# Moving the context's keys and values of a fused decoder kernel into its first attention, and reordering the wide attention's side work

## The chip, the cores and the metric

One core of a Trainium2 chip runs the whole program. The metric is device time in microseconds (us) of one execution; the time is the median of three timed runs. A core has a matrix engine (TensorE, PE in the profile, with its weight load PEld), a vector engine (VectorE, DVE), an activation engine (ScalarE, ACT), a general engine (GpSimd, POOL) and a sync engine that issues transfers (SyncE, SP). Matrix products land in PSUM (eight banks of 128 x 512 fp32); everything else lies in SBUF.

## What is computed

Two decoder layers on x of shape (2, 512, 256) with a context of shape (2, 1024, 256). Cut to what matters here:

```python
x = x + yat_attention(ln(x), L0_attn)                 # 16 heads of 16, scores (1+d)^2 / (1.1-d)
x = x + softmax_attention(ln(x), ctx, L0_xattn)       # 16 heads of 16, K = ctx @ Wk + bk, V = ctx @ Wv + bv
x = x + shared_and_top2_experts(ln(x), L0_ffn)
x = x + local_rope_attention(ln(x), L1_attn)
x = x + wide_attention(ln(x), ctx, L1_xattn)          # 8 heads of 64: K = ctx @ Wk, V = ctx @ Wv
x = x + hashed_experts(x, L1_ffn)
```

The context is an input, so its keys and values (256 columns in the second attention, 512 in the wide one) depend on nothing that the layers compute.

## The kernel before

The six parts run one after another as stages; all engines meet between two stages. `attention16` builds each of the first, second and fourth parts from four stages: `stage_norm` (layer norm, transposes, split of the weights), `stage_project`, `stage_attend`, `stage_out`. `attention_wide` has `stage_norm` and `stage_wide`. Tile names carry the stage: yan, yap, yaa, yao for the first attention, xan, xap, xaa, xao for the second, cn and c for the wide one. fp32 operands are kept as a high part and a low rest (`Pair`), and `matmul3` makes one product of three; the 16-wide heads use three bf16 parts in one stack of rows (`qst`, `kst`), which goes through device memory (`q_dram`, `k_dram`, `load_stacks`).

Within a stage each engine has its program written out, and semaphores tie them. In `stage_attend` a unit is one (head, two key tiles) step of 128 x 1024 scores. In the first attention ("yat") a unit is: two score products into one of three PSUM pairs (`scores`), two ACT passes (`reciprocals`, L770 and L773), one DVE pass (`weights`, L840); the weighted sums (`pv`, L734) follow six units later. Its groups of eight units end in `sums_before` (DVE), `sums` (ACT) and `sums_after` (DVE). It holds two accumulators and no side work; its eight output tiles are made in `stage_out`, and SP fills the experts' slots with blanks (`blank_slots`) from there. The second attention ("cross") interleaves side tasks (maxima, output tiles) through a ring of three PSUM banks.

`stage_wide` works on eight pairs of heads with eight units each. In a unit PE makes four score products (L1108, L1109), ACT one exponential (L1180), PE the weighted sum of two units earlier (`pv`, L1122), and POOL adds the unit's weights into `total` (L1051). Side tasks are listed by `side_tasks(p, i)`: PE puts them between the pieces of a unit, DVE and ACT do them after the unit's own work, in this order. Before, a pair does the next pair's 16 maxima in units 0 to 4, q and the two halves of k of the pair after it in units 4, 5 and 6 (PE product, ACT copy of the high part L1162 and its twin L1168, DVE rest L1207), v in units 5 and 7, `copy_acc` on DVE at unit 2 (L1237; the next pair's first weighted sum waits for it), and `divide` behind unit 4 (L1244 to L1246).

## Time and profile before

| | us |
|---|---|
| timed runs (median of 3) | 1479.8 (1477.38 to 1480.79) |
| the profiled execution | 1477.16, span 1475.4 |
| first attention: norm and projection, attention, output | 75, 157, 17 |
| second attention: norm and projection, attention, output | 46, 231, 10 |
| top-2 experts; local attention | 232; 171 |
| wide attention: norm, its front, its 64 units, its end | 15, 39, 234, 22 |
| hashed experts | 226 |

Stage lengths are read from the first instructions of the stages on the timeline. A row of a timeline has start, length, engine, line, operation, output <- inputs, count, and in brackets the idle time before it and what ended it. A row of the windows view has the stretch, its length, and for PE, PEld, DVE, ACT and POOL the busy time and the instruction count, then the granted TensorE clock as a share of 2.4 GHz, the busy share of the transfer engines and GB/s. A row of groups has the shapes, the count, busy time and mean of one in ns, and the idle time before.

### The profile page before, as it was taken

Reading aid. Unit: us, or ns where it says so; the run is one execution under the profiler, and the core shown is the slowest. Engines: PE = TensorE matmul, PEld = TensorE weight load, DVE = VectorE, ACT = ScalarE, POOL = GpSimd, SP = SyncE. Lnnn points to the kernel's source line nnn. Section 1 sums busy time; section 2 is a strip of 40 time slices with the busy share of each in tenths; the row PEclk is TensorE's granted clock in tenths of the full one; section 3 lists DMA queues with packets and bytes.
Section 4 is the critical chain, followed back from the end, with each engine's and each line's share of the span. In section 5 each row is a group of like instructions: output and inputs, shape, how many; then the busy total and the mean of one; then the engine's idle time right before and its main releaser. Section 6 shows DMA issues by size and latency. Waiting matters only on the chain. (4 is left out here: it accounts for less than half of the span.)

```text
span 1475.4 us, 21396 instructions
## 1 busy us (share of the span) xinstructions
PE 1182.9 (80%) x7228; PEld 769.2 (52%) x7228; DVE 939.0 (64%) x1751; ACT 717.6 (49%) x990; POOL 448.0 (30%) x386
## 2 busy tenths in 40 slices
PE   5467776889999959788838498479999996199995
PEld 4400014722233249788827376355555543189995
DVE  6657775599998345576657585366787663465664
ACT  3299992516665823343413154335555442454541
POOL 2320000361121225211444334216555464530014
PEclk9765558859999979999968699679999998599998
DMA  4341701441210013433240530100000000552324
GB/s 131 106 105 37 173 0 35 162 97 33 66 33 1 1 53 95 133 109 87 83 140 19 154 88 2 58 0 1 1 1 1 1 1 9 163 162 87 108 91 147
DMA packets 94793, 102.21 MB, mean 69 GB/s; under 512 B 16097, under 2 KB 84594, under 8 KB 93922
## 3 DMA queue, kind: packets, MB, share of 16 engines
q1 hardware_dynamic: 85762, 81.93, 19.9%
q0 software_dynamic: 4752, 13.09, 2.6%
q10 hardware_dynamic: 4176, 5.82, 1.4%
q8 instruction: 64, 1.05, 0.3%
q14 instruction: 39, 0.32, 0.1%
HBM read 72.47 MB, written 28.21 MB: 68 GB/s over the span
## 5 line engine op out<-in xcount | busy, mean ns | idle before, releaser
L763 ACT ACTIVATE xaa_probs<-xaa_sc 128x1024 f32<-128x1024 f32 x128 | 125.7, 1021 | 86.0 <-PE xaa_sc L707 85.9
L825 DVE TENSOR_REDUCE xaa_mx<-xaa_side 128x1 f32<-128x512 f32 x256 | 158.3, 681 | 12.5 <-PE xaa_side L685 12.0
L1051 POOL TENSOR_TENSOR c_total<-c_total,c_probs 128x1024 f32<-128x1024 f32 x48 | 117.3, 2444 | 73.4 <-ACT c_probs L1180 72.1
L840 DVE SCALAR_TENSOR_TENSOR yaa_probs<-yaa_sc,yaa_lnb 128x1024 f32<-128x1024 f32 x64 | 78.1, 1224 | 55.0 <-ACT yaa_lnb L773 55.0
L685 PE MATMUL xaa_side<-xa_kst,xa_qst 96*128 96x512 bf16 x256 | 106.5, 420 | 6.9 <-DVE xaa_mx L825 4.4
L1180 ACT ACTIVATE c_probs<-c_sc 128x1024 f32<-128x1024 f32 x64 | 65.6, 1024 | 95.0 <-PE c_sc L1109 94.6
L707 PE MATMUL yaa_sc<-ya_qst,ya_kst 96*128 96x512 bf16 x128 | 59.3, 565 | 50.6 <-DVE yaa_probs L840 38.0
L1214 DVE TENSOR_REDUCE c_mx<-c_side 128x1 f32<-128x512 f32 x128 | 83.7, 687 | 22.1 <-PE c_side L1077 22.0
L707 PE MATMUL xaa_sc<-xa_qst,xa_kst 98*128 98x512 bf16 x256 | 94.9, 388 | 1.6 <-ACT xaa_probs L763 1.3
L773 ACT ACTIVATE yaa_lnb<-yaa_lnb,yat_peak 128x1024 f32<-128x1024 f32 x64 | 73.5, 1149 | 2.1
L707 PEld LDWEIGHTS yaa_sc<-ya_qst,ya_kst 96*128 96x128 bf16 x128 | 8.5, 108 | 121.8 <-DVE yaa_probs L840 90.3
L770 ACT ACTIVATE yaa_lnb<-yaa_sc,yat_one 128x1024 f32<-128x1024 f32 x64 | 70.2, 1096 | 0.6 <-PE yaa_sc L707 0.6
L1122 PE MATMUL c_acc<-c_probs,c_v 128*64 128x512 f32 x256 | 68.6, 616 | 0.2
L734 PE MATMUL xaa_acc<-xaa_probs,xa_vaug 128*32 128x512 f32 x512 | 68.0, 604 | 0.4 <-ACT xaa_probs L763 0.4
L1925 POOL TENSOR_TENSOR f_cell_l<-f_raw,f_cell_h 128x768 fp32r<-128x768 f32 x18 | 33.0, 1834 | 114.9 <-ACT f_cell_h L2104 114.9
L1969 PE MATMUL f_up<-f_cell_h,f_xs_h 128*128 x184 | 54.7, 297 | 11.7 <-POOL f_cell_l L1925 11.4
L707 PEld LDWEIGHTS xaa_sc<-xa_qst,xa_kst 98*128 98x128 bf16 x256 | 23.9, 99 | 73.4 <-ACT xaa_probs L763 45.2
L2111 ACT ACTIVATE f_act_t<-f_up 128x256 f32<-128x256 f32 x64 | 24.0, 376 | 78.1 <-PE f_up L1971 78.1
L643 POOL TENSOR_TENSOR xaa_den<-xaa_den,xaa_rec 128x512 f32<-128x512 f32 x8 | 10.2, 1270 | 167.9 <-ACT xaa_rec L780 167.9
L1077 PE MATMUL c_side<-c_k,c_q 128*128 128x512 f32 x128 | 54.8, 463 | 7.5 <-DVE c_k L1207 7.4
L1659 ACT ACTIVATE g_h<-g_up 128x512 f32<-128x512 f32 x44 | 26.2, 595 | 71.1 <-PE g_up L1558 71.1
L1505 POOL DMA_INDIRECT g_back<-g_work,g_ids x22 | 21.2, 966 | 124.5 <-DVE g_work L1774 119.9
(568 smaller groups left out, 3665.5 us busy)
## 6 DMA issues: line engine op xcount, KB each, us to landing
g_raw<-in_L_ffn_W SPq DMA_DIRECT2D x64, 256.0 KB, 3.4
f_raw<-in_L_ffn_w_gate SPq DMA_DIRECT2D x32, 128.0 KB, 2.3
f_raw<-in_L_ffn_w_up SPq DMA_DIRECT2D x32, 128.0 KB, 2.4
f_raw<-in_L_ffn_w_down SPq DMA_DIRECT2D x32, 128.0 KB, 2.4
xa_k_parts<-xap_kc SPq DMA_DIRECT2D x4, 768.0 KB, 3.7
xn<-f_sorted ACTq DMA_DIRECT2D x23, 130.0 KB, 2.1
f_sorted<-blank SPq DMA_DIRECT2D x1, 2944.0 KB, 12.4
g_rows<-g_sorted POOLq DMA_DIRECT2D x22, 130.0 KB, 2.4
```

The costliest lines, as they stand in the source:

```text
L685: last = nc.tensor.matmul(ps[:, :], qst[0:ROWS, h, qt * P:(qt + 1) * P], kst[0:ROWS, h, half * 512:(half + 1) * 512], start=True, stop=True)
L707: last = nc.tensor.matmul(ps[:, half * 512:(half + 1) * 512], kst[0:rows, h, kt * P:(kt + 1) * P], qst[0:rows, h, :], start=True, stop=True)
L734: last = nc.tensor.matmul(out[VW * j:VW * (j + 1), :], m.vaug[:, b * kt_n + kt, 4 * g + j, :], probs[:, (4 * quad + j) % PR, i * 512:(i + ...
L763: nc.scalar.activation(probs[:, u % PR, 0:cols], sc[u % NS][:, 0:cols], ACT.Exp, scale=float(D) ** -0.5).then_inc(probs_ready, 1)
L770: nc.scalar.activation(lnb[:, u % 3, :], sc[u % NS][:, :], ACT.Ln, bias=R.yat_one[:, 0:1], scale=-1.0)\
L773: nc.scalar.activation(lnb[:, u % 3, :], lnb[:, u % 3, :], ACT.Exp, bias=R.yat_peak[:, 0:1], scale=-1.0).then_inc(rec_done, 1)
L825: ins = nc.vector.tensor_reduce(out=out[:, i // 2 % 4, i // 8, i % 2:i % 2 + 1], in_=ps[:, :], op=ALU.max, axis=AX.X)
L840: nc.vector.scalar_tensor_tensor(out=probs[:, u % PR, :], in0=sc[u % NS][:, :], scalar=3.0 + YAT_EPS, in1=lnb[:, u % 3, :], op0=ALU.add, o ...
L1051: nc.gpsimd.tensor_tensor(out, probs[:, (u - 1) % PR, :] if kt == 1 else out, probs[:, u % PR, :], ALU.add).then_inc(summed, 1)
L1122: last = nc.tensor.matmul(acc[D1 * j:D1 * (j + 1), :], v[:, p // 2 % 2, kt, at:at + D1], probs[:, u % PR, j * 512:(j + 1) * 512], start=kt ...
L1180: nc.scalar.activation(probs[:, u % PR, :], sc[u % 2][:, :], ACT.Exp, scale=float(D1) ** -0.5)\
L1214: last = nc.vector.tensor_reduce(out=mx[:, p % 2, i // 8, i // 2 % 4, i % 2:i % 2 + 1], in_=ps[:, :], op=ALU.max, axis=AX.X)
```

## The change

Five things are done together.

1. The first projection (yap) also loads the wide attention's Wk and Wv and the second attention's Wk and bk. Once its own products have been made, ACT and POOL split them into `R.xnT` (which is free then) and `m.wk_cross`.
2. The first attention gets 40 side tasks of six products each through one PSUM bank (one accumulator is left instead of two): eight "parts" (the second attention's keys, taken apart in three bf16 parts by DVE and POOL), 16 "keys" and 16 "values" of the wide attention (one DVE copy each), all stored to device memory. Four of its output tiles are made there as well. Its `sums_after` goes to POOL, and `blank_slots` goes to the second attention.
3. The second attention neither loads and splits Wk nor projects k; SP loads the stacks of its keys at the start of the projection.
4. The wide attention neither loads, splits nor multiplies Wk and Wv: keys and values are loaded, two pairs at a time. DVE's rest of k now takes both inputs from SBUF (`kraw`, `k1`).
5. In `stage_wide` the maxima form one stream (two a unit, three units ahead of the next pair), q and k of two pairs later stand at units 0, 1 and 2, and `divide` is cut in two, behind units 5 and 7.

```diff
@@ stage_project, ACT and POOL, kind == "yat"
+                    act.wait_ge(later_in, 16 * (3 + KE))
+                    act.wait_ge(v_mm, n_v)
+                    nc.scalar.activation(R.xnT.hi[:, :, :], wide_full[:, :, :], ACT.Copy).then_inc(later_high, 1)
...
+                if kind == "yat":
+                    pool.wait_ge(later_high, 1)
+                    nc.gpsimd.tensor_tensor(R.xnT.lo[:, :, :], wide_full[:, :, :], R.xnT.hi[:, :, :].bitcast(FP32),
+                                            ALU.subtract)
...
@@ stage_project, SP
+                if cross:
+                    for gr in range(G):
+                        load_stacks(sp, m, gr, "k")
...
@@ stage_attend
-    NS, NA = (3, 2) if yat else (2, 1)
+    NS, NA = (3, 1) if yat else (2, 1)
...
+            if yat:
+                first, last = G * UPG + 14, G * UPG + 14 + 3 * ST
+                return [task for n, task in enumerate(later_tasks) if u == 2 + 3 * n // 2] + [
+                    ("out", 0, t) for t in range(ST) if u == first + 3 * t]
...
+                    if kind == "parts":
+                        bias = m.bk_cross[:, i // CHUNKS:i // CHUNKS + 1]
+                        high, rest = later_k[:, n % 2, 2, :], later_rest[:, n % 2, :]
+                        if n >= 2:
+                            dve.wait_ge(parts_out[n % 2], 16 * (n // 2))
...
                     if yat:
+                        for _ in side_tasks(u + 1):
+                            side(n)
+                            n += 1
                         weights(u)
-                        if u >= 2 and after(u - 2) is not None:
-                            sums_after(after(u - 2))
...
@@ stage_wide
+    MAXIMA, RATE, LEAD = 16, 2, 3
...
+        at = MAXIMA + RATE * (LEAD + p * CT + i)
+        out = [("max", n // MAXIMA, n % MAXIMA) for n in range(at, min(at + RATE, MAXIMA * PAIRS))]
         if i == 3 and p >= 1:
             out.append(("den", p - 1, 0))
-        if p + 1 < PAIRS:
-            out += [("max", p + 1, k) for k in range(16 * i // 5, 16 * (i + 1) // 5) if i < 5]
-            if i == 6:
-                out.append(("rows", p + 1, 0))
-        if p // 2 + 1 < PAIRS // 2:
-            out += [("v", p // 2 + 1, 2 * (p % 2) + k) for k, at in enumerate((5, 7)) if i == at]
+        if p + 1 < PAIRS and i == 6:
+            out.append(("rows", p + 1, 0))
         if p + 2 < PAIRS:
-            out += [(kind, p + 2, c) for kind, c, at in (("q", 0, 4), ("k", 0, 5), ("k", 1, 6)) if i == at]
+            out += [(kind, p + 2, c) for kind, c, at in (("q", 0, 0), ("k", 0, 1), ("k", 1, 2)) if i == at]
...
+                            last = nc.vector.tensor_tensor(k1[other, slot, at], kraw[own, p % 2, at],
+                                                           k1[own, slot, at].bitcast(FP32), ALU.subtract)
...
                     if i == LAG and p >= 1:
                         copy_acc(p - 1)
...
-                    if i == 4 and p >= 1:
+                    if i == 5 and p >= 1:
                         divide(p - 1)
+                    if i == 7 and p >= 1:
+                        scale(p - 1)
```

POOL in the first projection, between its squares for the norms and its last bf16 parts; before:

```order
L486 TENSOR_TENSOR yap_aux<-yap_qk 128x256 x16
L491 TENSOR_TENSOR yap_qc<-yap_rest,yap_qc 128x512 x2
L491 TENSOR_TENSOR yap_kc<-yap_rest,yap_kc 128x512 x2
L491 TENSOR_TENSOR yap_qc<-yap_rest,yap_qc 128x512 x2
L491 TENSOR_TENSOR yap_kc<-yap_rest,yap_kc 128x512 x2
```

and now:

```order
L495 TENSOR_TENSOR yap_aux<-yap_qk 128x256 x16
L500 TENSOR_TENSOR xnT_l<-yap_wide_full,xnT_h 128x2048
L505 TENSOR_TENSOR ya_wk_cross_l<-yap_cross_full,ya_wk_cross_h 128x256 x2
L510 TENSOR_TENSOR yap_qc<-yap_rest,yap_qc 128x512 x2
L510 TENSOR_TENSOR yap_kc<-yap_rest,yap_kc 128x512 x2
```

Three operations with both inputs in SBUF have come in ahead of the parts.

DVE at the start of the first attention's units, where `yaa_probs` is a unit's DVE pass; before:

```order
L840 SCALAR_TENSOR_TENSOR yaa_probs<-yaa_sc,yaa_lnb 128x1024 x14
L849 COPY yaa_accs<-yaa_acc 128x512
L853 STREAM_SHUFFLE yaa_den<-yaa_accs 128x512
L854 TENSOR_SCALAR yaa_den<-yaa_den 128x512
L840 SCALAR_TENSOR_TENSOR yaa_probs<-yaa_sc,yaa_lnb 128x1024 x3
L862 TENSOR_TENSOR yaa_den<-yaa_den,yaa_rec 128x512
```

and now (from the first unit on):

```order
L955 SCALAR_TENSOR_TENSOR yaa_probs<-yaa_sc,yaa_lnb 128x1024
L903 TENSOR_SCALAR yaa_later_k<-yaa_side,ya_bk_cross 128x512
L905 SCALAR_TENSOR_TENSOR yaa_later_rest<-yaa_side,ya_bk_cross,yaa_later_k 128x512
L955 SCALAR_TENSOR_TENSOR yaa_probs<-yaa_sc,yaa_lnb 128x1024
L903 TENSOR_SCALAR yaa_later_k<-yaa_side,ya_bk_cross 128x512
L905 SCALAR_TENSOR_TENSOR yaa_later_rest<-yaa_side,ya_bk_cross,yaa_later_k 128x512
L955 SCALAR_TENSOR_TENSOR yaa_probs<-yaa_sc,yaa_lnb 128x1024 x2
```

A "parts" task's two operations stand ahead of the unit's own pass in two units of three.

DVE in one pair of the wide attention, from the maxima behind the last k or v to the last part of `divide`; before:

```order
L1214 TENSOR_REDUCE c_mx<-c_side 128x1 x6
L1237 COPY c_acc_s<-c_acc 128x512
L1214 TENSOR_REDUCE c_mx<-c_side 128x1 x3
L1223 COPY c_total<-c_side 128x512
L1214 TENSOR_REDUCE c_mx<-c_side 128x1 x7
L1230 TENSOR_TENSOR c_mxm<-c_mx 128x8
L1207 TENSOR_TENSOR c_q<-c_side,c_q 64x512 x2
L1244 TENSOR_TENSOR c_total<-c_total 128x512
L1245 SCALAR_TENSOR_TENSOR c_total<-c_total 128x512
L1246 SCALAR_TENSOR_TENSOR xn<-c_acc_s,c_total 128x512
```

and now, from unit 0 of a pair to the end of unit 5:

```order
L1339 TENSOR_REDUCE c_mx<-c_side 128x1 x2
L1336 TENSOR_TENSOR c_q<-c_side,c_q 64x512 x2
L1339 TENSOR_REDUCE c_mx<-c_side 128x1 x2
L1324 TENSOR_TENSOR c_k<-c_kraw,c_k 64x512 x2
L1362 COPY c_acc_s<-c_acc 128x512
L1339 TENSOR_REDUCE c_mx<-c_side 128x1 x2
L1324 TENSOR_TENSOR c_k<-c_kraw,c_k 64x512 x2
L1339 TENSOR_REDUCE c_mx<-c_side 128x1 x2
L1348 COPY c_total<-c_side 128x512
L1339 TENSOR_REDUCE c_mx<-c_side 128x1 x2
L1355 TENSOR_TENSOR c_mxm<-c_mx 128x8
L1339 TENSOR_REDUCE c_mx<-c_side 128x1 x2
```

`copy_acc` (c_acc_s) had only maxima ahead of it in its pair; now q and the first half of k stand ahead of it.

## Rows read from the trace of the kernel before

**Rows 1.** Windows view: the first attention and the wide attention's units

```profile
75.00:230.00 155.00, 110.72 (x384) 14.86 (x384) 104.99 (x118) 147.91 (x145) 7.62 (x9) 0.62 0.32 75
993.00:1227.00 234.00, 231.89 (x1055) 129.66 (x1055) 164.78 (x221) 118.34 (x150) 132.21 (x55) 1.00 0.00 1
```

**Rows 2.** Timeline of the first projection: last value product, DVE's norms

```profile
46.70 0.28 PE L96 MATMUL yap_v<-ya_wvh,xnT_l 128*128 128x256 f32 x1
...
49.80 7.94 DVE L448 TENSOR_TENSOR yap_qk<-yap_qk,yap_lns 128x256 f32<-128x256 f32 x16
```

**Rows 3.** Groups by shape on POOL, whole span

```profile
L1925 POOL TENSOR_TENSOR f_cell_l<-f_raw,f_cell_h 128x768 fp32r<-128x768 f32 x18 | 33.0, 1834 | 114.9 <-ACT f_cell_h L2104 114.9
...
L643 POOL TENSOR_TENSOR xaa_den<-xaa_den,xaa_rec 128x512 f32<-128x512 f32 x8 | 10.2, 1270 | 167.9 <-ACT xaa_rec L780 167.9
...
L644 POOL TENSOR_SCALAR xaa_den<-xaa_den 128x512 f32<-128x512 f32 x8 | 5.0, 619 | 0.7
...
L491 POOL TENSOR_TENSOR yap_qc<-yap_rest,yap_qc 128x512 bf16<-128x512 f32 x4 | 4.5, 1154 | 17.4 <-ACT yap_qc L398 17.4
```

**Rows 4.** Timeline of the first attention's start

```profile
77.93 6.36 POOL L637 TENSOR_TENSOR x<-x,ya_bo 128x256 f32<-128x256 f32 x8
...
78.73 1.22 DVE L840 SCALAR_TENSOR_TENSOR yaa_probs<-yaa_sc,yaa_lnb 128x1024 f32<-128x1024 f32 x1 [11.20 <-ACT yaa_lnb L773]
...
80.91 1.23 DVE L840 SCALAR_TENSOR_TENSOR yaa_probs<-yaa_sc,yaa_lnb 128x1024 f32<-128x1024 f32 x1 [0.96 <-ACT yaa_lnb L773]
```

**Rows 5.** Timeline of the first attention's output stage, its last four tiles

```profile
241.34 7.07 PE L898 MATMUL yao_y<-ya_wo,ya_out 128*128 128x256 f32 x32
```

**Rows 6.** DMA issues on the page: blanks, and stores of three-part keys

```profile
xa_k_parts<-xap_kc SPq DMA_DIRECT2D x4, 768.0 KB, 3.7
...
f_sorted<-blank SPq DMA_DIRECT2D x1, 2944.0 KB, 12.4
```

**Rows 7.** Timeline of the second projection, DVE

```profile
275.75 0.75 DVE L471 SCALAR_TENSOR_TENSOR xap_rest<-xap_feat,xa_bq,xap_qc 128x512 f32<-128x512 f32 x1 [0.65 <-POOL xap_kc L491]
```

**Rows 8.** Windows view: all transfer engines full, loads of the second attention's stacks

```profile
301.00:304.00 3.00, 3.00 (x6) 0.52 (x5) 3.00 (x6) 0.00 (x0) 3.00 (x1) 0.50 1.04 220
```

**Rows 9.** Timeline of the wide attention's norm and its first score product

```profile
949.15 1.22 DVE L264 TENSOR_TENSOR c_wkl<-c_wk,c_wkh 128x1024 fp32r<-128x1024 f32 x1
...
992.91 0.40 PE L1108 MATMUL c_sc<-c_q,c_k 128*128 128x512 f32 x1
```

**Rows 10.** Timeline of PE in the wide attention: q of one pair, and the next score

```profile
1065.95 0.39 PE L94 MATMUL c_side<-xnT_h,c_wqh 128*128 128x512 f32 x1
...
1067.34 0.39 PE L1108 MATMUL c_sc<-c_q,c_k 128*128 128x512 f32 x1
```

**Rows 11.** Timeline of ACT, POOL and DVE in that attention's pairs, and at its end

```profile
1036.36 0.86 DVE L1230 TENSOR_TENSOR c_mxm<-c_mx 128x8 f32<-128x8 f32 x1
...
1066.88 0.85 DVE L1230 TENSOR_TENSOR c_mxm<-c_mx 128x8 f32<-128x8 f32 x1
...
1067.54 1.20 ACT L1162 ACTIVATE c_q<-c_side 64x512 fp32r<-64x512 f32 x2 [2.29 <-PE c_side L96]
...
1071.16 2.76 POOL L1051 TENSOR_TENSOR c_total<-c_total,c_probs 128x1024 f32<-128x1024 f32 x1 [3.45 <-ACT c_probs L1180]
1071.71 2.76 DVE L1246 SCALAR_TENSOR_TENSOR xn<-c_acc_s,c_total 128x512 f32<-128x512 f32 x1
...
1236.07 0.69 DVE L1246 SCALAR_TENSOR_TENSOR xn<-c_acc_s,c_total 128x512 f32<-128x512 f32 x1
```

**Rows 12.** Windows view: behind DVE's wide front, before PE's products of maxima

```profile
963.00:965.00 2.00, 0.00 (x0) 0.01 (x1) 1.38 (x2) 1.68 (x3) 1.89 (x3) 0.61 0.00 0
```

**Rows 13.** Timeline of PE behind two idle stretches

```profile
965.02 4.73 PE L1077 MATMUL c_side<-c_k,c_q 128*128 128x512 f32 x8 [3.74 <-DVE c_k L1207]
...
969.56 0.80 PE L94 MATMUL c_side<-xnT_h,c_wqh 128*128 128x512 f32 x1
...
1231.45 1.08 PE L1090 MATMUL c_side<-c_total,c_ones 128*64 128x512 f32 x4 [3.55 <-issue]
```

More of the change, by code:

```diff
@@ L193, in setup_work, with stage_norm @@
     return before, behind
-def stage_norm(nc, R, tag, loads=(), padded=None, splits=(), ahead=(), setup=None):
+def stage_norm(nc, R, tag, loads=(), padded=None, splits=(), ahead=(), setup=None, whole=3):
     with stage(nc, R, tag) as s:
@@ L209, in stage_norm @@
         to_split = s.sem("to_split")
-        n_split = min(3, len(loads)) if splits else 0
+        n_split = min(whole, len(loads)) if splits else 0
         scale_ready, normed_odd = s.sem("scale_ready"), s.sem("normed_odd")
@@ L316, in stage_project @@
     keys = kt_n * P
-    chunks = [(b, w, k, c) for b in range(B) for w, n in (("q", 1), ("k", keys // 512)) for k in range(KE)
-              for c in range(n)]
+    chunks = [(b, w, k, 0) for b in range(B) for w in ("q" if cross else "qk") for k in range(KE)]
     n_tok = 0 if cross else 2 * NT
@@ L750, in _ @@
                             pv((u - LAG) // 4, (u - LAG) % 4)
-                        for _ in range((due + (piece if window else 2 - piece)) // 3):
+                        share = (due if piece == 1 else 0) if yat else (due + (piece if window else 2 - piece)) // 3
+                        for _ in range(share):
                             side(n)
@@ L1055, in _, with side @@
             def _(pe):
-                def side(n):
-                    kind, p, i = order[n]
+                def side(task):
+                    kind, p, i = task
+                    if kind == "k":
+                        return
+                    n = number[task]
                     ps = side_ps[n % 3]
@@ L1126, in _ @@
                 for n in range(len(before)):
-                    side(n)
+                    side(order[n])
                 n = len(before)
@@ L1145, in _, with side @@
                 copies = [0]
-                def side(n):
-                    kind, p, i = order[n]
+                def side(task):
+                    kind, p, i = task
+                    n = number.get(task)
                     if kind == "den":
@@ L1161, in side @@
                             own, slot = halves(j)[0], p % RP * 2 + j
-                            last = nc.scalar.activation(first[own, slot, at], side_ps[n % 3][own, :], ACT.Copy)
+                            last = nc.scalar.activation(first[own, slot, at], full[own, :], ACT.Copy)
                         last.then_inc(high_done, 1)
@@ L1172, in _ @@
                 for n in range(len(before)):
-                    side(n)
+                    side(order[n])
                 n = len(before)
@@ L1191, in _, with side @@
                 highs = [0]
-                def side(n):
-                    kind, p, i = order[n]
+                def side(task):
+                    kind, p, i = task
+                    if kind == "k":
+                        highs[0] += 1
+                        dve.wait_ge(high_done, highs[0])
+                        at = slice(i * 512, (i + 1) * 512)
+                        for j in range(2):
+                            own, other = halves(j)
+                            slot = p % RP * 2 + j
+                            last = nc.vector.tensor_tensor(k1[other, slot, at], kraw[own, p % 2, at],
+                                                           k1[own, slot, at].bitcast(FP32), ALU.subtract)
+                        last.then_inc(k_low, 1)
+                        return
+                    n = number[task]
                     ps = side_ps[n % 3]
                     dve.wait_ge(side_mm, n + 1)
-                    if kind in "qk":
+                    if kind == "q":
                         highs[0] += 1
```

296 lines of the change are left out of this document (203 added, 93 removed).

## The prediction, made before the changed kernel ran

> **What bounds the kernel now.** I read the windows view first, one window for each stage that the change touches, then the timeline inside them, then the groups by shape, and the issues of transfers last. [rows 1] has the two stages that matter. In the first attention ACT is busy for 147.91 of 155 us and PE works at 0.62 of its clock, which is 1.2 GHz most of the time; DVE and POOL have room. In the wide attention's units PE is busy for 231.89 of 234 us at the full clock, so there PE is the bound and a removed product should come out of the time in full. The span is 1475.4 and the execution 1477.16; the median is 1479.8, 2.6 above it. I sum against 1477.16 and add the 2.6 at the end. A measurement of this kernel can tell about 0.2%, 3.0 us, from no change.
>
> **First projection: +5.3 (0 to +6.5).** The last value product begins at 46.70 and DVE's 16 norms run from 49.80 to 57.74 [rows 2]. Behind the value products ACT now copies 128x2048 (to about 49.0, estimated), and POOL subtracts 128x2048 with both inputs in SBUF: 768 columns take 1834 ns [rows 3], 2048 take 4.7 or 4.9 by that rate, so 49.0 to 53.7. DVE's norms have two SBUF inputs as well. [rows 11] show such a meeting: the DVE operation of 128x512 at 1071.71 takes 2.76 beside POOL's of 2.76, and the same line takes 0.69 at 1236.07, where POOL is idle; it ended 0.55 after POOL's end, so it stood still until then and then did its 0.69. Norms from 49.8 thus wait until 53.7, 3.9 us, and POOL's two 256-wide splits (0.7 each, 1834/3) slip in as well: 3.9 + 1.4 = 5.3. At best ACT or PE is late anyway and it costs nothing. The Trainium skill ("SBUF — State Buffer", section "Who interferes with whom") says that the port pair shared by VectorE and GpSimd is held for a whole instruction and that a VectorE instruction with two SBUF inputs meets a GpSimd one that reads SBUF; by that rule the sum stays 5.3. The other reading of the row, a DVE four times slower while POOL works, would give 3.9 × 3/4 + 1.4 = 4.3.
>
> **First attention: +6.5 (+3 to +13), its sums +2.4, its output stage -6.9.** A unit takes 80.91 - 78.73 = 2.18 us [rows 4], ACT's two passes. DVE's own is 1.22, so 0.96 a unit is free, and a task comes in two units of three. Keys and values cost one DVE copy of 0.69 (the size of the row at 1236.07): hidden, but for a slip where it stands ahead of the unit's pass. The parts cost DVE 2 × 0.69 = 1.38, more than 0.96, and POOL 0.62 + 1.15 [rows 3]. Moreover POOL's eight bias adds run from 77.93 to 84.29 [rows 4], the first part's rest waits for them, its store takes about 3.7 to land [rows 6], and the third part waits for that store, with DVE's unit pass behind it, and ACT behind that pass. That chain ends some 4.2 later than the unit wants it; two slips of 0.4 make +4.9 (3 to 10: the lower end without the stores' queue, the upper with every second part late). Coupling of the 32 other tasks +1.6 (0 to 3), 0.05 each. The sums after each group move from DVE (3 × 0.69) to POOL: 1.27 + 0.62 + 1.27 + 1.27 = 4.43 [rows 3]; only the last stands in the open, 4.43 - 2.07 = +2.4. Four output tiles leave the output stage, whose last four take 7.07 [rows 5]: 6.9 of it, since they overlap at the seam. Blanks leave it too, and land in the second attention, whose transfer engines are idle there: the larger takes 12.4 us [rows 6], both about 26.5 by 220 GB/s [rows 8], all landed by about 473, far from that stage's end; SP's issues of 17.6 stand ahead of a late placement with some 2 us to spare. Cost 0, up to 3 if that cover is gone.
>
> **Second attention: -10.4 (-12 to -3).** A chunk of 512 takes DVE 0.75 and 0.65 of waiting [rows 7], 1.37 on average; eight chunks of k fall away, 11.2. But the stacks (3.1 MB) take 14.6 us at 220 GB/s [rows 8] from the stage's start, and q's own stores and loads queue behind them: 1.9 comes back, -9.3. In the norm two splits of Wk go; the 1.22 of a split four times as wide [rows 9] is their upper bound: -1.1.
>
> **Wide norm and front: -5.1.** Two DVE splits of 1.22 [rows 9] and their share of the wait for the weights: -2.9. In the front, which ends with the first score at 992.91, the chain through ACT's copies is what it was; v's tasks go and six maxima come: -2.2.
>
> **The wide units: +3.6 (-34 to +17), the largest term by far.** *Removed from PE:* q's first six products run from 1065.95 to the next score at 1067.34 [rows 10], 1.4 for six. The loop held 12 such of k (16.8), 12 of v (twice the products of half the columns, with a little more for their starts 1.45 each, 17.4) and six maxima more than now (0.25 each, 1.5): 35.7. A pair would fall from 30.5 (1066.88 - 1036.36, the same step in two pairs [rows 11]) to about 25.1.
>
> *Given back, first stall:* q and the first half of k of two pairs later now stand ahead of `copy_acc` on DVE. Counted from a pair's first score: q's products end at 4.1, ACT copies until 5.5 (1.20 for two [rows 11]), its twin until 6.8, the unit's exponential until 7.85, k's copies until 9.05. k's rest now takes both inputs from SBUF, and POOL's addition of unit 1, 2.4 long (132.21 / 55 [rows 1]), has begun at 7.95: DVE stands until 10.35, then does 2 × 0.69 and the copy of 0.69: 12.5. PE wants to start the new pair's weighted sum at 8.3 and waits 4.2; pairs 1 to 5, 5 × 4.2 = 21.0. Behind that copy DVE's maxima queue, and PE's next maxima wait for them. Read as a slower rate instead, it would be 5.0. Without any blocking it would be 2.9. Range 0 to 5 each, 0 if the score products still find work for PE.
>
> *Second stall:* `mxm` has two inputs in SBUF (0.86 now beside POOL [rows 11]), and so have two parts of `divide`, which come one unit later than before with POOL's additions around them. By the same counting mxm ends at 23.3 and divide's first two at 29.4, the rows of the next pair and its first maxima late by 2.8: pairs 1 to 4, 11.2 (0 to 11.2). Pair 0 loses 1.8; pairs 5 to 7 have output tiles to fill the gaps. The loads of keys and values, two pairs at a time, meet idle transfer engines (share 0.00 [rows 1]) and cost nothing; were they late, PE's first score of a pair would stand still.
>
> *The clock:* before, PE never rested long in these units (mean 1.00 [rows 1]). After 3.74 us of idle PE had the granted clock at 0.61 [rows 12] and its products at 969.56 stood 0.43 apart, 1.2 GHz, for some 4 us [rows 13], 2.1 us lost; after 3.55 us idle a product of the same stage still took its full-speed 1.08 [rows 13]. Stalls of 4.2 lie on the side of the first. Five of them, 2.1 each, taken at half: +5.3 (0 to 19 with the second stalls).
>
> -35.7 + 1.8 + 21.0 + 11.2 + 5.3 = +3.6.
>
> **The sum.** 5.3 + 6.5 + 2.4 - 6.9 - 10.4 - 5.1 + 3.6 = -4.6: 1472.6 for the profiled execution, 1475.2 for the median. Local attention, experts and hash are untouched.
>
> **The rivals.** *PE stays the bound* in the wide units: DVE gets its k rest in between POOL's additions, or the scores made ahead cover the wait. For it: POOL is busy for only 132 of 234 us and DVE for 165 [rows 1]. Against: the order puts `copy_acc` behind k in every pair. The time: the other terms are -8.2, and the units give -35.7 + 1.8: 1479.8 - 42.1 = 1437.7. Chance 0.20.
>
> *Slower, the clock of the first attention:* its PE is at 1.2 GHz most of the time because it rests in each unit [rows 1]. A task adds six products of 512 columns, 1.3 us at 2.4 GHz and 2.6 at 1.2. Three units at 1.2 GHz then need about 9.1 us of PE where ACT needs 3 × 2.18 = 6.54. If the clock stays down, each three units last 2.6 longer: +50 for all 58 units with tasks, +25 for half, 1500. It decides from about a sixth of the units on. For it: 0.62 stands in the row. Against: PE busier has the clock up in the wide units. Chance 0.12.
>
> *Slower, the clock of the wide units:* it falls at each of nine stalls, 9 × 2.1 = 18.9 instead of 5.3: 1475.2 + 13.6 = 1488.8. For it: the row at 965.02; against: the one at 1231.45. It decides from five falls on, where the change breaks even. Chance 0.18.
>
> *It doesn't do what it says:* the loads of the ready stacks hold the second projection as long as its k did, and 3 are won instead of 10.4: 1482.6. For it: the transfer engines are full during such loads [rows 8], and everything of q waits in that queue. Against: the loads can start with the stage. Chance 0.05.
>
> **The numbers.** The forecast case (1466 to 1484) has 0.45, and its part above 1482.8 is 0.05 and between 1476.8 and 1482.8 is 0.11. Faster: 0.29 + 0.20 = 0.49, with a little from the fifth case 0.50; same 0.13; slower 0.05 + 0.12 + 0.18 and the rest, 0.37. The range runs from 1440, just above the first rival's time, to 1492, which takes in the third; the second and half of the first are outside, about 0.2.
>
> **What would show it.** First projection: a hole of about 4 us in DVE's L448 norms (their new line) beside one POOL operation of 128x2048. First attention: 161 to 166 us from first to last unit, with one DVE wait of some 4 us for a transfer near 85, and the granted clock still near 0.6 or above; were it 0.5 and PE's busy share full, the second rival holds. Second projection: some 23 us. Wide units: `mxm` to `mxm` of 32.1 us in pairs 1 to 4 (25 by the first rival); PE idle some 4 us in each before a weighted sum, released by DVE's `c_acc_s`; DVE's rest of k with a mean far above 0.69; the granted clock between 0.9 and 1.0. The prediction is wrong if that mean is near 0.69 with PE busy throughout (then 1438 to 1450), or if the first attention exceeds 175 us.

## The result: slower by 1.6%, and the profile after

The changed kernel takes 1504.0 us in the median (1501.4 to 1504.9), the one before 1480.3 in the same measurement; the ratio is 1.0159 (95% interval 1.0139 to 1.018). One of the four executions of the kernel c4 below was a slow one of 3736.6; its median of 1499.1 counts it, and is 1497.2 without it. The profiled execution is 1503.8 with a span of 1502.1, 26.7 us longer than before. Read from the first and last instructions of the stages on both timelines, the 26.7 stand here, beside what the prediction had:

| stretch | before | after | change | predicted |
|---|---|---|---|---|
| start to the first attention's first score | 75.3 | 80.8 | +5.5 | +5.3 |
| first attention | 157.0 | 177.1 | +20.1 | +8.9 |
| its output stage, to the next transposes | 22.4 | 15.0 | -7.4 | -6.9 |
| second norm | 7.7 | 6.6 | -1.1 | -1.1 |
| second projection | 32.3 | 25.4 | -6.9 | -9.3 |
| second attention and output | 248.3 | 248.7 | +0.4 | 0 |
| experts and local attention | 401.5 | 403.8 | +2.3 | 0 |
| wide norm and front | 48.3 | 43.7 | -4.6 | -5.1 |
| wide units | 235.0 | 247.3 | +12.3 | +3.6 |
| wide end, to the hashed experts' first product | 61.3 | 67.5 | +6.2 | 0 |
| the rest | 186.2 | 186.1 | -0.1 | 0 |

Four rows hold 28.5 of the miss of 31.3: the first attention 11.2, the wide units 8.7, the wide end 6.2, the second projection 2.4. The windows view of the kernel after, of the two stages of [rows 1] (the stretch and its length, then PE, PEld, DVE, ACT, POOL busy, the granted clock):

```profile
81.00:250.00 169.00, 137.77 (x656) 64.83 (x654) 122.02 (x145) 148.81 (x143) 53.12 (x53) 0.95 0.34 102
1001.00:1249.00 248.00, 215.58 (x835) 104.87 (x835) 170.40 (x206) 118.35 (x150) 132.81 (x55) 0.91 0.05 18
```

PE in the wide units was busy for 231.89 of 234 us and now rests for 32.4 of 248. ACT in the first attention does the same 148 us of work, in 169 us instead of 155. And the clock has changed sides: 0.62 has become 0.95 in the first attention, 1.00 has become 0.91 in the wide one.

**First projection.** The timeline after, which answers to [rows 2]:

```profile
49.56 4.50 POOL L500 TENSOR_TENSOR xnT_l<-yap_wide_full,xnT_h 128x2048 fp32r<-128x2048 f32 x1 [6.99 <-ACT xnT_h L399]
50.28 12.65 DVE L457 TENSOR_TENSOR yap_qk<-yap_qk,yap_lns 128x256 f32<-128x256 f32 x16
54.02 2.11 POOL L505 TENSOR_TENSOR ya_wk_cross_l<-yap_cross_full,ya_wk_cross_h 128x256 fp32r<-128x256 f32 x2
```

DVE's 16 norms last 12.65 instead of 7.94 us, and begin half a microsecond later. The first of them takes 4.22 by itself, where one takes 0.59 before: it ends 0.44 behind POOL's operation of 128x2048.

**First attention.** DVE at its start (compare [rows 4]):

```profile
84.42 1.23 DVE L955 SCALAR_TENSOR_TENSOR yaa_probs<-yaa_sc,yaa_lnb 128x1024 f32<-128x1024 f32 x1 [11.70 <-ACT yaa_lnb L871]
...
95.42 0.75 DVE L903 TENSOR_SCALAR yaa_later_k<-yaa_side,ya_bk_cross 128x512 bf16<-128x512 f32 x1 [2.18 <-DMA xa_k_parts<-yaa_later_k]
...
101.33 2.34 DVE L955 SCALAR_TENSOR_TENSOR yaa_probs<-yaa_sc,yaa_lnb 128x1024 f32<-128x1024 f32 x2
104.70 0.75 DVE L903 TENSOR_SCALAR yaa_later_k<-yaa_side,ya_bk_cross 128x512 bf16<-128x512 f32 x1 [1.03 <-PE yaa_side L96]
...
108.00 0.75 DVE L903 TENSOR_SCALAR yaa_later_k<-yaa_side,ya_bk_cross 128x512 bf16<-128x512 f32 x1 [0.62 <-PE yaa_side L96]
...
109.45 2.34 DVE L955 SCALAR_TENSOR_TENSOR yaa_probs<-yaa_sc,yaa_lnb 128x1024 f32<-128x1024 f32 x2
```

From 101.33 to 109.45 three units pass in 8.1 us; at 2.18 each they were 6.5. DVE is busy for 6.4 us of them and twice waits for PE, since the one side bank can take the next part's products only when the last part's rest has been read. By the count of DVE's weight passes, the units are 8.8 late at unit 14, 9.0 at unit 44 and 15.3 at the last: the parts lose 8.8, the next 30 units (keys and half the values) 0.2, and the last twenty, in which four output tiles stand between the values, 6.3. Such a tile, on the timeline of PE and ACT:

```profile
203.04 1.99 PE L759 MATMUL yaa_side<-ya_wo,xn 128*128 128x256 f32 x8 [0.34 <-DVE yaa_later L912]
204.97 1.06 PE L831 MATMUL yaa_acc<-yaa_probs,ya_vaug 128*32 128x512 f32 x8
205.97 0.60 PE L804 MATMUL yaa_sc<-ya_qst,ya_kst 96*128 96x512 bf16 x2
...
206.61 1.12 ACT L868 ACTIVATE yaa_lnb<-yaa_sc,yat_one 128x1024 f32<-128x1024 f32 x1 [1.21 <-PE yaa_sc L804]
```

PE waits in order for the bank, behind that come the weighted sums and only then the next scores, and ACT, the bound, rests for 1.21. At the end, PE's last products and POOL's last sums:

```profile
239.40 1.92 PE L831 MATMUL yaa_acc<-yaa_probs,ya_vaug 128*32 128x512 f32 x16
...
245.67 3.64 PE L831 MATMUL yaa_acc<-yaa_probs,ya_vaug 128*32 128x512 f32 x16 [4.35 <-DVE yaa_probs L955]
...
252.75 1.26 POOL L719 TENSOR_TENSOR yaa_den<-yaa_den,yaa_rec 128x512 f32<-128x512 f32 x1 [5.77 <-ACT yaa_rec L878]
...
256.15 1.26 POOL L725 TENSOR_TENSOR ya_out<-yaa_accs,yaa_den 128x512 f32<-128x512 f32 x1
```

Sixteen such products took 1.92 us at 239.40, as the last sixteen did before the change; behind a rest of 4.35 they take 3.64.

**Second projection.** SP issues the stores of q from 287.5 on, behind twelve loads of stacks. The view of transfers has 11.9 us from issue to landing for them, 2.8 before. ACT can issue the first loads of q's stacks only at 301.2, and PE starts when they have landed, at 305.0, 4.8 behind DVE's last value (300.2); before, that step took 1.0. ACT's and PE's rows, and a window that shows the transfer engines 91% busy over the whole stage:

```profile
287.53 5.62 SPq L533 DMA_DIRECT2D xa_q_parts<-xap_qc  x4
301.18 1.26 ACTq L546 DMA_DIRECT2D xa_qst<-xa_q_parts  x3
304.97 1.46 PE L782 MATMUL xaa_side<-xa_kst,xa_qst 96*128 96x512 bf16 x3 [5.59 <-DMA xa_qst<-xa_q_parts]
```

```profile
279.00:305.00 26.00, 19.84 (x121) 17.97 (x122) 9.20 (x21) 7.49 (x10) 4.68 (x4) 0.83 0.91 200
```

**Wide units.** DVE, POOL and PE at the start of a pair (compare [rows 10, 11]):

```profile
1033.26 2.35 POOL L1170 TENSOR_TENSOR c_total<-c_probs 128x1024 f32<-128x1024 f32 x1 [5.56 <-ACT c_probs L1302]
...
1034.51 2.35 DVE L1324 TENSOR_TENSOR c_k<-c_kraw,c_k 64x512 fp32r<-64x512 f32 x2 [0.87 <-ACT c_k L1284]
1036.78 0.68 DVE L1362 COPY c_acc_s<-c_acc 128x512 f32<-128x512 f32 x1
...
1037.56 1.98 PE L1238 MATMUL c_acc<-c_probs,c_v 128*64 128x512 f32 x4 [3.95 <-ACT c_probs L1302]
...
1047.96 1.89 DVE L1355 TENSOR_TENSOR c_mxm<-c_mx 128x8 f32<-128x8 f32 x1
```

The rest of k takes 2.35 instead of 1.39: it stands still until POOL's addition ends at 1035.6. The copy of the sums comes behind it, and PE, which names ACT as what it waited for but starts 0.1 behind that copy, has rested for 3.95. This row occurs five times, with 3.95 or 3.96. The windows of its clock:

```profile
1031.00:1037.50 6.50, 2.60 (x10) 1.07 (x10) 5.58 (x8) 6.33 (x10) 2.95 (x2) 0.87 0.00 0
1037.50:1042.00 4.50, 4.44 (x10) 2.16 (x10) 3.65 (x5) 1.88 (x3) 1.75 (x1) 0.50 0.00 0
```

Behind each of the five rests PE runs at 1.2 GHz for some 5 to 6 us, and the four products that take 1.08 at full speed take 1.98. The second rest of a pair, 1.61 or 1.59 before a product of maxima, is shorter than predicted, but the clock fell behind it too in two pairs of four (0.50 from 1090.5 to 1093.7):

```profile
1089.90 0.50 PE L1193 MATMUL c_side<-c_k,c_q 128*128 128x512 f32 x1 [1.61 <-DVE c_mx L1339]
1090.34 1.93 PE L1238 MATMUL c_acc<-c_probs,c_v 128*64 128x512 f32 x4
```

`mxm`, 8 elements a partition, stands still for 1.7 of its 1.89. A pair lasts 33.6 to 34.5 us from `mxm` to `mxm`, where 30.5 were needed with k's and v's products.

**Wide end.** Its four output tiles at the end of the span, PE's timeline:

```profile
1252.00 1.98 PE L1206 MATMUL c_side<-c_total,c_ones 128*64 128x512 f32 x4 [3.55 <-issue]
1258.35 3.75 PE L1211 MATMUL c_side<-c_wo,xn 128*128 128x256 f32 x8 [4.38 <-DVE xn L1375]
```

The same idle stretches stood there before (3.55 and 4.38). Then the four products behind the first took 1.08, and of the four output tiles only the first, of eight products, took 3.45; now the four products take 1.98 and three tiles 3.75, 3.78 and 3.60, and the stage is 6.2 longer with no instruction more. This does not come with the change each time: c3 and c4 below leave the wide attention as it is in the changed kernel, and there the same stretch lasts 61.3 and 61.4, as before. What decides it is open.

The windows of the kernel before, behind its rest of 3.55, show that the clock fell there too, only later: the four products of [rows 13] were done at full speed, and 0.6 behind them it was at 0.50.

```profile
1231.40:1232.60 1.20, 1.08 (x4) 0.23 (x4) 0.04 (x1) 0.00 (x0) 0.00 (x0) 1.00 0.00 0
1233.20:1236.90 3.70, 0.00 (x0) 0.03 (x1) 2.13 (x4) 1.26 (x2) 0.00 (x0) 0.50 0.00 0
```

### The profile page after: what moved, and what is told of

It reads as the page before. It is cut to its first block and busy times, and to the rows that moved or that the text cites. A ratio compares the mean times of both kernels' runs of the same rounds, so it can differ in the third digit from the quotient of the medians.

```text
span 1502.1 us, 21431 instructions
## 1 busy us (share of the span) xinstructions
PE 1170.1 (78%) x7132; PEld 769.3 (51%) x7132; DVE 951.8 (63%) x1747; ACT 708.9 (47%) x973; POOL 495.1 (33%) x429
## 5 line engine op out<-in xcount | busy, mean ns | idle before, releaser
L940 DVE TENSOR_REDUCE xaa_mx<-xaa_side 128x1 f32<-128x512 f32 x256 | 158.3, 680 | 16.9 <-PE xaa_side L782 16.6
L1339 DVE TENSOR_REDUCE c_mx<-c_side 128x1 f32<-128x512 f32 x128 | 83.2, 682 | 22.4 <-PE c_side L1193 22.1
L1238 PE MATMUL c_acc<-c_probs,c_v 128*64 128x512 f32 x256 | 77.0, 684 | 20.1 <-ACT c_probs L1302 19.8
L1193 PE MATMUL c_side<-c_k,c_q 128*128 128x512 f32 x128 | 60.3, 490 | 25.0 <-DVE c_mx L1339 13.0
L868 ACT ACTIVATE yaa_lnb<-yaa_sc,yat_one 128x1024 f32<-128x1024 f32 x64 | 70.5, 1102 | 11.2 <-PE yaa_sc L804 11.1
L804 PE MATMUL yaa_sc<-ya_qst,ya_kst 96*128 96x512 bf16 x128 | 40.5, 403 | 26.7 <-DVE yaa_probs L955 14.2
L1193 PEld LDWEIGHTS c_side<-c_k,c_q 128*128 128x128 f32 x128 | 27.3, 215 | 59.3 <-DVE c_mx L1339 31.4
```

What stands on the lines that cost most here:

```text
L804: last = nc.tensor.matmul(ps[:, half * 512:(half + 1) * 512], kst[0:rows, h, kt * P:(kt + 1) * P], qst[0:rows, h, :], start=True, stop=True)
L868: nc.scalar.activation(lnb[:, u % 3, :], sc[u % NS][:, :], ACT.Ln, bias=R.yat_one[:, 0:1], scale=-1.0)\
L940: ins = nc.vector.tensor_reduce(out=out[:, i // 2 % 4, i // 8, i % 2:i % 2 + 1], in_=ps[:, :], op=ALU.max, axis=AX.X)
L1193: last = nc.tensor.matmul(ps[:, :], q1[:, slot, qt * P:(qt + 1) * P], k1[:, slot, c * 512:(c + 1) * 512], start=True, stop=True)
L1238: last = nc.tensor.matmul(acc[D1 * j:D1 * (j + 1), :], v[:, p // 2 % 2, kt, at:at + D1], probs[:, u % PR, j * 512:(j + 1) * 512], start=kt ...
L1339: last = nc.vector.tensor_reduce(out=mx[:, p % 2, i // 8, i // 2 % 4, i % 2:i % 2 + 1], in_=ps[:, :], op=ALU.max, axis=AX.X)
```

## The experiments

The theory after the comparison: in the wide units the whole loss is the copy of the sums, queued on DVE behind the rest of k, and the clock that each such rest of PE brings down. In the first projection and attention it is DVE standing still for POOL, and the one side bank.

**c1, the copy ahead of the rest of k.**

```diff
-                    if i == LAG and p >= 1:
+                    ahead = p + 2 < PAIRS
+                    if i == LAG and p >= 1 and not ahead:
                         copy_acc(p - 1)
-                    for _ in side_tasks(p, i):
+                    for task in side_tasks(p, i):
+                        if i == LAG - 1 and p >= 1 and task[0] == "k":
+                            copy_acc(p - 1)
                         side(order[n])
```

> Theory (the copy queued behind DVE's rest of k is what stops PE, and each such stop of 4 us brings the clock down): with the copy ahead of that rest, PE's idle stretch before the first weighted sum falls from 3.95 us to about 0.7, a second one of about 1.4 appears before ACT's exponential of unit 1, the granted clock stays at 1.00, and each of five pairs wins about 1.9 of waiting and 2.4 of clock: the units last about 226 us instead of 247.6 and the median is about 1483. Rival (ACT's copies of k ahead of the exponential of unit 1 hold PE as long): 3.3 us of idle, the clock falls all the same, the units last about 244 and the median is about 1500.

1469.6 us, ratio 0.9929 (0.9905 to 0.9952) to the kernel before: this one edit turns 1.6% slower into 0.7% faster. The units last 215.5 instead of 247.3. PE's timeline and a window of one pair:

```profile
1035.30 1.08 PE L1238 MATMUL c_acc<-c_probs,c_v 128*64 128x512 f32 x4 [0.74 <-issue]
```

```profile
1044.80:1072.40 27.60, 25.52 (x107) 12.24 (x106) 24.05 (x30) 16.67 (x23) 17.09 (x7) 1.00 0.24 77
```

The rest is 0.74 as expected, the clock 1.00, and a pair lasts 27.6. The expectation was still 13 too high: it left the second stall in place, and that went too. In the shifted pair DVE's `mxm` falls between two additions of POOL and takes 0.17 in six pairs, and 1.89 in one; after the change it was the other way round. POOL's additions still slow the rest of k, to 2.36, but nobody waits for it. The rival, ACT's copies, is refuted.

**c2, q and k one unit later** (`("q", 0, 1), ("k", 0, 2), ("k", 1, 3)`), the order on DVE otherwise as changed.

> q and the halves of k stand at units 1, 2 and 3 instead of 0, 1 and 2. Theory: both the copy of the sums and the exponential of unit 1 are then ahead of k, PE has no idle stretch above 1 us at a pair's start, the clock stays up, and the units last about 222 us; median about 1478. Rival (the maxima of the pair after next begin at unit 5 and then wait for k, and DVE's rest meets POOL's additions of units 2 and 3): the stall moves to unit 4 or 5 with 3 to 4 us, and the units last 240 or more, median 1496.

1499.5 (ratio 1.0138, 1.0112 to 1.0164), the units 247.9. Neither expected outcome came: the theory had no rest above 1 us at a pair's start. Its mechanism stands: now q's rest, which waits for ACT, stands ahead of the copy. DVE, then PE:

```profile
1029.02 1.39 DVE L1336 TENSOR_TENSOR c_q<-c_side,c_q 64x512 fp32r<-64x512 f32 x2 [3.20 <-ACT c_q L1284]
1030.44 0.69 DVE L1362 COPY c_acc_s<-c_acc 128x512 f32<-128x512 f32 x1
```

```profile
1031.24 1.55 PE L1238 MATMUL c_acc<-c_probs,c_v 128*64 128x512 f32 x4 [2.19 <-issue]
```

A rest of 2.19 was enough for the clock to fall (0.66 in the 5 us behind it), and so were the rests of 1.75 to 1.77 before maxima in four of the five pairs (0.50 in the 3.2 us behind each).

**c3, the four tiles back in the first attention's output stage** (the tiles are taken out of `side_tasks`, and `stage_out` gets them as before).

> The first attention's four early output tiles are made in its output stage again. Theory (each of them holds the one PSUM bank of the side tasks, PE waits in order for DVE's copy, and ACT waits for scores behind it): the last quarter of the attention gets 6 to 7 us shorter, the output stage 7 longer, the median within 1.5 us of 1504. Rival, as the prediction had it (tiles in the attention cost nothing): 6.9 slower, 1511.

1500.9, 3 less than the changed kernel, whose own runs reach down to 1501.4. From first score to the output stage's first product 170.1 instead of 177.1, and from there to the next transposes 22.3 instead of 15.0: 7.0 against 7.3. The tiles bring nothing in either place, and cost in the attention what the prediction had entered as a pure gain.

**c4, POOL's splits behind its bf16 parts in the first projection** (the two loops change places).

> POOL's split of the wide weights and of Wk stands behind its bf16 parts in the first projection. Theory (DVE's norms stand still for POOL's 4.5 us operation, and POOL has about 6 us before the first attention starts): DVE's 16 norms take 8 us instead of 12.2 and the first attention starts 4 to 5 us earlier; median about 1499.5. Rival (the norms were waiting for something else, or POOL's 6.6 us now hold the stage's end): 0 to 1 us.

1499.1. DVE's norms and POOL's split, on the timeline:

```profile
51.26 7.99 DVE L457 TENSOR_TENSOR yap_qk<-yap_qk,yap_lns 128x256 f32<-128x256 f32 x16
...
70.89 4.49 POOL L504 TENSOR_TENSOR xnT_l<-yap_wide_full,xnT_h 128x2048 fp32r<-128x2048 f32 x1
```

The norms are back at 7.99, the first attention starts at 77.3 instead of 80.8, and POOL's 6.1 us cost nothing where they now stand. That is 3.5 of the expected 4 to 5; the norms began 1.0 later in this run.

**d2, the wide attention's tasks in the order of before**, with keys and values loaded.

> The changed kernel with the wide attention's tasks in the order of before (16 maxima in units 0 to 4, q and k at 4, 5 and 6, divide behind unit 4), keys and values still loaded. Theory (the new order is the whole loss, since it sets q and k ahead of the copy of the sums): no idle stretch of PE above 2 us, the clock at 1.00, a pair of 26 to 28 us, and about 1470 for the median. Rival (the stream of maxima is needed once k's and v's products are gone, since 16 maxima of 0.69 in five units hold DVE for 11 us): a pair of 29 to 30 us, 1482 to 1490.

1499.2 (1.0119, 1.0089 to 1.0149), the units 248.6. So the new order is not the loss: the old one, with k's and v's products taken out, stands still as long, in another place. DVE, then PE:

```profile
1053.79 3.44 DVE L1325 TENSOR_TENSOR c_k<-c_kraw,c_k 64x512 fp32r<-64x512 f32 x2
1057.27 1.38 DVE L1346 TENSOR_SCALAR c_q<-c_side 1x512 fp32r<-1x512 f32 x2
```

```profile
1058.70 0.80 PE L1225 MATMUL c_sc<-c_q,c_k 128*128 128x512 f32 x1 [4.29 <-DVE c_q L1346]
```

Here the next pair's rows wait behind the rest of k, which stands still for POOL twice over, and the pair's first score waits for them: 4.29, and the clock falls (0.83 in each of three windows of 30 us). Neither of the two outcomes that I had written down named this wait.

**d3, POOL's additions of units 1 and 2 left out.**

```diff
+                    if kt in (1, 2):
+                        nc.gpsimd.memset(out[:, 0:1] if kt == 1 else out[:, 1:2], 1.0).then_inc(summed, 1)
+                        continue
+                    nc.gpsimd.tensor_tensor(out, probs[:, u % PR, :] if kt == 3 else out, probs[:, u % PR, :],
```

> The changed kernel, where POOL leaves out its additions of units 1 and 2 of each pair (two tiny memsets stand in their place), so that the sum of the weights lacks them. Theory (DVE's rest of k, with two SBUF inputs, stands still while POOL's addition runs): both rests of k take 0.69 an operation, the copy of the sums is ready 0.95 earlier and PE's idle stretch is 3.0 instead of 3.95; the clock still falls; the units last about 5 us less, median about 1499. Rival (the rest is slow by itself, or the wait is for ACT's copies alone): its mean and the 3.95 stay, 1504.

The sum of the weights lacks these two units here. The time is 1489.5 (1.0054, 1.0034 to 1.0075), the units 234.8. DVE, then PE:

```profile
1033.15 1.39 DVE L1327 TENSOR_TENSOR c_k<-c_kraw,c_k 64x512 fp32r<-64x512 f32 x2 [0.86 <-ACT c_k L1287]
1034.46 0.68 DVE L1365 COPY c_acc_s<-c_acc 128x512 f32<-128x512 f32 x1
```

```profile
1035.24 1.33 PE L1241 MATMUL c_acc<-c_probs,c_v 128*64 128x512 f32 x4 [2.99 <-issue]
```

All 32 operations of k's rest take 0.684 to 0.689 here, against up to 1.76 with the additions, and PE's rest is 2.99 or 3.00 for 3.95, as expected. So DVE does stand still for POOL, and the waiting in between makes no work slower: 2.35 less 1.39 is 0.96, and 1.10 of POOL's addition were left when the rest of k began. The Trainium skill ("SBUF — State Buffer", section "Who interferes with whom") states that a VectorE instruction with two SBUF inputs contends with a GpSimd instruction that reads SBUF, and that the port pair they share is an exclusive lock; the trace agrees. The time fell by more than the 5 expected, because behind the shorter rests the clock held up better (0.91 to 0.95): of the 12.5 that the units lose, 6.7 are busy time of PE.

**d4, the rest filled with 16 products that nobody reads.**

```diff
+                        if piece == 2 and u % CT == LAG and 1 <= u // CT <= 5:
+                            nxt = number[next(t for t in order[n:] if t[0] != "k")]
+                            pe.wait_ge(side_done, nxt - 2)
+                            for _ in range(16):
+                                nc.tensor.matmul(side_ps[nxt % 3][:, :], k1[:, u // CT % RP * 2, 0:P],
+                                                 q1[:, u // CT % RP * 2, :], start=True, stop=True)
```

> The changed kernel with 16 idle products of 512 columns (3.7 us at full speed), whose result nobody reads, in front of the first weighted sum of pairs 1 to 5, where PE would wait 3.95 us for the copy of the sums. Theory (the rest itself brings the clock down and costs a second time): the weighted sum starts as late as before, but four of its products take 1.08 instead of 1.98 and the granted clock stays 1.00; about 2.4 us less a pair, 12 in all, median 1492. Rival (the clock falls for another reason, or costs nothing since other waits follow): 1504 or, with the filling on the path, a few us more.

1488.3 (1.0055, 1.0036 to 1.0073): 15.7 less than the changed kernel, with 80 products more. PE:

```profile
1031.82 3.94 PE L1254 MATMUL c_side<-c_q,c_k 128*128 128x512 f32 x16
1035.73 1.08 PE L1238 MATMUL c_acc<-c_probs,c_v 128*64 128x512 f32 x4
```

The copy comes no sooner, but the weighted sum takes 1.08 again and the clock is 1.00 in windows over pairs 1 to 3. The units last 237.0, 10.3 less, and this is what the filling is shown to give. The profile has the wide end at 62.6 instead of 67.5 as well, but c3 and c4 have 61.3 and 61.4 there without any filling.

**d1, e1 and e2, the mends together.** d1 has c1, c4, and in the first attention POOL's bias additions behind the parts and the last group's sums on DVE. In d1 the last group's result has its sign turned; e2 is the same with the sign right. e1 is e2 with SP's stack loads of the third and fourth group behind the first stores of parts.

```diff
-                for gr in range(GR):
+                for gr in range(GR - 1 if yat else GR):
...
                 sums_before(GR - 1)
+                if yat:
...
+                    dve.wait_ge(den_rec, gr + 1)
+                    link(nc.vector.tensor_tensor(d, d, r, ALU.mult))
+                    link(nc.vector.scalar_tensor_tensor(out=d, in0=d, scalar=-2.0, in1=r, op0=ALU.add, op1=ALU.mult))
+                    dve.wait_ge(divided, GR - 1)
+                    nc.vector.tensor_tensor(m.outT[gr // G][:, gr % G, :], a, d, ALU.mult).then_inc(divided, 1)
```

> Four edits together: the copy of the sums ahead of k's rest in the wide attention, POOL's weight splits behind its bf16 parts in the first projection, POOL's eight bias additions behind the parts in the first attention, and the last group's sums of the first attention on DVE. From 1469.6 with the first alone: 4 less for the splits, 2.4 for the parts (the first store's 92.6 comes that much earlier), 2.2 for the sums (4.43 on POOL against 3 operations of 0.69 on DVE): 1461, between 1457 and 1466. If the parts are held by their stores alone, 1464; if the stage's clock falls behind the earlier end, as it may, 1466 or more.

> The four mends alone, with the sign of the last sums right: 1463.6, as the same edits gave before, within 2.

> The four mends of the run before (with the sign of the last sums right) and one more: in the first attention SP issues the loads of the third and fourth group's stacks behind the first stores of the parts. Theory (the third part waits for the first store, and that store for 18 stack loads in front of it, 87.1 to 92.5): DVE's wait of 2.5 us for the transfer shrinks below 0.5 and the first attention lasts 2 us less than with the four mends; 1461 to 1462. Rival (the store needs its 5.4 us by itself): no change, 1463.6.

d1: 1463.6 (0.9884, 0.9865 to 0.9902). e2: 1462.2 (0.9869, 0.9849 to 0.9889), the fastest kernel of this study. Against the changed kernel the parts' phase is only 0.6 to 0.8 shorter (after 14 units 39.4 us in e2 and 39.6 in d1, against 40.2), and in c4, where the bias additions stand as in the changed kernel, it takes 39.3, so they were not what held it.

e1: 1464.5 (0.9899, 0.9882 to 0.9917), so nothing was won, and its units 8 to 20 take 3.5 longer. The wait for the transfer did go, and another of the same length stood in its place, on DVE:

```profile
89.39 0.75 DVE L906 TENSOR_SCALAR yaa_later_k<-yaa_side,ya_bk_cross 128x512 bf16<-128x512 f32 x1 [2.38 <-PE yaa_side L96]
```

The theory that the first stores hold the parts is refuted.

**f1 and f2, parts in every second unit**, on e2; f2 with the tiles in the output stage besides.

```diff
-                return [task for n, task in enumerate(later_tasks) if u == 2 + 3 * n // 2] + [
+                return [task for n, task in enumerate(later_tasks)
+                        if u == (2 + 2 * n if n < n_parts else 18 + 11 * (n - n_parts) // 8)] + [
```

> The four mends, and the eight parts tasks of the first attention stand in every second unit instead of two in three, the keys and values in eight of eleven units behind them. Theory (two parts cost DVE 3.0 us and with three weight passes of 1.21 and the waits for the one side bank 8.1 us for three units of 6.54; the parts phase loses 1.6 per three units by this ring): two units with one part need 2 x 1.21 + 1.5 = 3.9 of DVE, less than 4.36, so the first 14 units lose 3 to 4 us instead of 8.5 and the median falls to about 1457.5. Rival (the loss is the clock, which is at 1.2 GHz at the stage's start, or the first store's landing): 1461 to 1462.

> As f1, with the four early output tiles of the first attention in its output stage again. Theory from c3 (7 us won in the last quarter, 7.3 lost in the output stage): within 1.5 of f1. With the values denser now (8 in 11 units) the tiles could cost more in the attention: then up to 3 faster.

f1: 1471.6 (0.9943, 0.992 to 0.9965). f2: 1463.8 (0.9889, 0.9859 to 0.992). After 14 units f1 stands at 35.7 us from the first weight pass, e2 at 39.4 and the kernel before at 31.3: the spacing of the parts was worth 3.7, as expected, and 4.4 of their loss stay. But the keys behind them are denser now, and at unit 44 the gain is gone in both kernels (108.9 in f1, 109.2 in f2, 109.1 in e2). The units end at 166.8 in f1, 160.9 in e2 and 154.7 in f2: between the denser values the four tiles cost 12.1 (f1 against f2), where they cost 7.0 in c3, and the output stage gives 7.5 of it back.

## Why the prediction failed, point by point

It said 1475.2, faster with a chance of 0.50, and a range up to 1492. The time is 1504.0. One of its own signs of being wrong came as well: the first attention lasts 177.1, above its 175.

- **First projection, +5.3.** Measured +5.5. Right, by its mechanism too: the norms stood still for POOL's operation, and no longer did when that was moved (c4).
- **Second norm, wide norm and front, output stage.** -1.1, -4.6 and -7.4 for -1.1, -5.1 and -6.9. Right.
- **First attention, "Output stage -6.9".** The step that failed first. The four tiles were credited where they left and not charged where they went. They cost 7 us there (c3), through the one side bank and PE's order. "Coupling of the 32 other tasks +1.6" was too much for them: 30 units with keys and values lost 0.2.
- **"The parts +4.9 (3 to 10)".** Measured 8.8. The sum had one wait of 4.2 for a store and "two slips of 0.4". The store wait was there (2.18), but to take it away changed nothing (e1). The sum had no wait for the one side bank: three units took 8.1 us instead of 6.54, and with the parts further apart 3.7 came back (f1). The rest of the 8.8 stays open; PE runs at 1.2 GHz in part of that stretch, which no run took away.
- **"Only the last stands in the open, +2.4".** Measured 4.5 for the tail, from the last weight pass on. The sums took what was said; PE's last sixteen products added 1.7, at the low clock behind the tail's rest of 4.35.
- **Second projection, -9.3.** -6.9. "1.9 comes back" was too small: 4.8 us pass between the last value and PE's start, for 1.0 before, as q's stores land 11.9 us after their issue behind the loads of the ready stacks. This is read from the profile; no run moved those loads.
- **The wide units, +3.6.** Measured +12.3. The waits themselves were well met: first stall 3.95 for 4.2, in the five pairs and at the place named; second 1.6 for 2.8; PE's idle time grew by 29.8, against 34 in the sum. Two terms were off. The floor: PE is busy for 201.5 in c1, where the 232.9 of before less the 35.7 removed make 197.2. And **"The clock ... taken half: +5.3"**: all five rests brought it down, two of the second ones too, and PE was busy for 13.9 more than in c1; filling the five rests gave back 10.3 (d4). A rest of 3.74 with a fall and one of 3.55 without had been weighed as an even chance. The second reading was too short: it ended with the four products at full speed, and the clock was down 0.6 later. It should have been taken as a fall each time, as behind the rests of 2.19 and of 2.99, here.
- **The wide end, 0.** +6.2, of which 5.6 is the clock. The stage holds rests of 3.55 and 4.38 before and after; the rest of 4.38 was followed by some 3 us at the low clock in one kernel and by 13 in the other. As c3 and c4 have nothing of it, it is not shown to come from the change; 0 may have been right.
- **The rivals.** "Slower, the clock of the wide units" (0.18) had the right mechanism and gave 1488.8. Its units, +17.2, were 4.9 too many; the 15.2 that it lacked in all lie in the first attention, the end and the second projection. The clock of the first attention went the other way: busier, PE ran at 0.95. "PE stays the bound" (1437.7) did not happen, but c1 shows how near it lay: one copy moved by one place, and the units are 19.5 faster than before.
- **The experts and local attention** are 2.3 longer, untouched. In the profiles of the other kernels with the same code there the stretch lasts between 401.0 (c4) and 404.7 (e2), so this lies within the spread of single executions.

What the change as a whole is worth when its stalls are mended: e2 is 18 us under the kernel before. The first attention still costs 18 (175.2 us for 157.0), and the wide units (215.5 for 235.0), the second projection (24.6 for 32.3) and the first attention's output stage (16.6 for 22.4) bring in more.

## What to carry to other kernels

Where a side task is moved ahead of a short operation that frees a buffer for the bound engine, look first at what that operation then queues behind; put the freeing copy first and the side work behind it. Price a rest of TensorE twice, once for the rest and once for the products at the low clock behind it, and do this for rests that were there already. Work that is taken out of one stage has its cost counted at the place it goes to, by the one bank it has to pass, not by the busy share of its engines.

## What the runs showed of the hardware that I had not expected

- Idle work can be worth its time: with 80 products that nobody reads the wide units were 10.3 us shorter (d4), since PE's clock stayed at 2.4 GHz behind them.
- Behind rests of 2.19 and of 1.75 us in a dense stretch the clock went down each time (c2), and behind one of 1.61 in two pairs of four (the changed kernel). Behind 3.55 before the change [rows 13] and 3.53 in c1 four products still ran at full speed, and the clock was down some 0.2 to 0.6 us behind their end. How long it stays down also varies for one and the same stretch of code. In the wide end of the changed kernel the eight products of each of the first three tiles took 3.75, 3.78 and 3.60, where they take 1.99; in c1 the first two tiles took 3.75 and 3.78 and the third 3.52, and in c2 and the kernel before only the first took 3.46 and 3.45. The rest of 4.37 or 4.38 ahead of them was the same in all four.
- An 8-element operation on DVE can take 1.89 us: the rest of POOL's addition, to 1049.8, and not its own work (0.17).
